# Row tiles streamed ahead of the edge counts, and all seven root blocks beside the groups

**Profiler page.** The page is one execution under the profiler, slowest core; times in us unless marked ns, Lnnn a source line. Parts: engine busy times, 40 slices in busy tenths (PEclk is TensorE's granted clock), DMA queues, the critical chain, the costliest instruction groups (busy, mean ns, idle before and its releaser), DMA issues.

```text
span 1554.8 us, 24446 instructions
## 1 busy us (share of the span) xinstructions
PE 1494.2 (96%) x8678; PEld 852.0 (55%) x8678; DVE 756.0 (49%) x1472; ACT 378.7 (24%) x628; POOL 31.1 (2%) x48
## 2 busy tenths in 40 slices
PE   1499999999999999999999999999999999999998
PEld 1344455555555555555556565656565555556564
DVE  7688865366546637844343424242524232333233
ACT  6778861210111112211111111111120201111110
POOL 2400000000000000000000000000000000000000
PEclk9799999999999999999999999999999999999999
DMA  5100001132223121212020201111201102020100
GB/s 203 48 9 18 25 13 48 59 118 87 73 83 121 57 75 36 60 41 68 21 68 24 64 30 57 36 52 42 62 1 58 47 27 64 10 73 0 46 17 17
DMA packets 97630, 79.97 MB, mean 51 GB/s; under 512 B 5190, under 2 KB 86036, under 8 KB 97568
## 3 DMA queue, kind: packets, MB, share of 16 engines
q1 hardware_dynamic: 88560, 71.47, 15.3%
q10 hardware_dynamic: 9008, 7.68, 1.6%
HBM read 74.79 MB, written 3.84 MB: 51 GB/s over the span
## 4 chain that ended last, share of the span: by engine, by line
PE 95%; DVE 3%; ACT 1%; issue 1%; DMA 0%; SPq 0%; POOL 0%; DVEq 0%; ACTq 0%
PE pair L1598 24%; PE trio L1624 24%; PE trio L1473 13%; PE trio L1542 12%; PE trio L1616 8%; PE trio L1495 5%; PE trio L1442 3%; PE pair L1452 2%; PE trio L1532 1%; PE trio L1479 1%; PE trio L1636 1%; DVE part L957 1%; DVE tile_max L1022 0%; PE trio L1684 0%; ACT h_a L701 0%
## 5 line engine op out<-in xcount | busy, mean ns | idle before, releaser
L1624 PE MATMUL trio<-counts,late 128*128 (+2 forms) x2100 | 371.9, 339 | 0.0
L1624 PEld LDWEIGHTS trio<-counts,late 128*128 (+2 forms) x2100 | 205.3, 98 | 164.3
L1124 DVE SCALAR_TENSOR_TENSOR late<-pair,sc,late 128x384 f16<-128x384 f32 x120 | 74.1, 618 | 292.0 <-ACT late L811 289.9
L1598 PE MATMUL pair<-w_split,h_b 128*128 128x384 f16 (+1 forms) x1260 | 205.7, 326 | 0.0
L1473 PE MATMUL trio<-h_a,w_split 128*128 128x416 f16 x1134 | 204.4, 339 | 0.0
L1542 PE MATMUL trio<-counts,h_b 128*128 128x416 f16 (+3 forms) x1080 | 190.8, 339 | 0.0
L811 ACT ACTIVATE late<-pair,sc 128x384 f16<-128x384 f32 x120 | 69.8, 581 | 448.6 <-PE pair L1598 448.6
L1598 PE MATMUL pair<-w_split,h_a 128*128 128x384 f16 (+1 forms) x1080 | 176.5, 326 | 0.0
L1598 PEld LDWEIGHTS pair<-w_split,h_b 128*128 (+2 forms) x1260 | 126.6, 100 | 78.5
L1294 DVE SCALAR_TENSOR_TENSOR part<-trio,sc,inv 128x416 f32<-128x416 f32 (+1 forms) x105 | 68.4, 652 | 199.8 <-PE trio L1624 197.4
L1473 PEld LDWEIGHTS trio<-h_a,w_split 128*128 128x128 f16 x1134 | 109.4, 97 | 87.3
(11 more groups left out here) (201 smaller groups left out, 1090.6 us busy)
## 6 DMA issues: line engine op xcount, KB each, us to landing
w_split<-in_L_gnn_w_rel_dram SPq DMA_DIRECT2D x42, 448.0 KB, 4.0
late<-in_L_gnn_w_rel_dram SPq DMA_DIRECT2D x36, 256.0 KB, 3.2
w_split<-in_L_gnn_w_rel_dram SPq DMA_DIRECT2D x21, 384.0 KB, 3.0
late<-in_L_gnn_w_rel_dram SPq DMA_DIRECT2D x18, 384.0 KB, 3.1
late<-in_L_gnn_w_rel_dram SPq DMA_DIRECT2D x18, 192.0 KB, 2.8
h_b<-in_x_dram SPq DMA_DIRECT2D x6, 576.0 KB
h_b<-in_L_gnn_w_root_dram SPq DMA_DIRECT2D x1, 3136.0 KB, 15.0
w_split<-in_L_gnn_w_root_dram SPq DMA_DIRECT2D x7, 448.0 KB, 3.7
```

Source lines behind the costliest of these rows:

```text
L1124: V.scalar_tensor_tensor(out=lo, in0=pair[0:rows, bank, 0:RELS * P], scalar=c_(l, M_SCALE)[0:rows], in1=hi, op0=ALU.mult, op1=ALU.subtract ...
L1598: last = M.matmul(pair[0:rows, bank, 0:RELS * P], h_in[l][:, ph, k, bass.ds(j * P, rows)], w_split[:, k, pw, 0:RELS, :].rearrange("p m e - ...
L1624: last = M.matmul(trio[:, slot, c, 0:cw], msgs[pm][0:rows, bass.ds(j, 1), r * P:(r + 1) * P].rearrange("p j e -> p (j e)"), counts[0:rows, ...
```

**Old kernel.**

| what | before |
|---|---|
| time, median of 3 runs | 1555.66 us (1555.23 to 1555.89) |
| profiled execution, its own time | 1556.57 us |
| its span in the trace | 1554.8 us |
| TensorE, VectorE, ScalarE, GpSimd busy | 96%, 49%, 24%, 2% |
| VectorE busy in 20:30, 30:40, 40:50, 50:60, 60:70 us | 9.81, 9.66, 5.54, 6.35, 4.24 us |
| TensorE busy in 50:60, 60:70, 70:80, 80:90 us | 6.96, 2.32, 7.66, 10.00 us |
| granted TensorE clock in those four | 0.56, 0.67, 0.57, 1.00 |

**Computes.**

```python
h = jnp.maximum(_layernorm(x), 0.0)                       # 1250 x 768
h = jnp.concatenate([h, node_emb[node_type]], axis=-1)    # 1250 x 896
for w_rel, w_root, b in layers:                           # widths 896, 768, 768
    xw = jnp.einsum('nd,rde->rne', h, w_rel)
    msg = xw[edge_type, src]
    count = segment_sum(one_hot(edge_type, 3), dst)
    msg = msg * where(count > 0, 1 / max(count, 1), 0)[dst, edge_type][:, None]
    h = relu(segment_sum(msg, dst) + h @ w_root + b)
return x + h
```

**Patch.**

- `x` is loaded by the sync queue in three parts, and the root weights in two; the codes of the sources in one transfer for each tile in place of four.
- Row statistics, inverse roots and normalised rows are made in two parts (tiles 0 to 3, and 4 to 9). The transposes go by units of half a row tile (3 transposes, 384 columns) through six banks, in place of six steps over all row tiles.
- The scale of `h` comes from a reduction over a broadcast copy of the embeddings on VectorE; the join across partitions (on GpSimd) for it is gone. The root weights' maximum is taken in seven pieces between the units.
- Count tiles are zeroed at the start: one pair by VectorE, three by ScalarE, one by ScalarE behind the keys.
- The node halves (`h0n`) and the second weight block are split beside the groups, the low halves by VectorE in place of GpSimd. `types_hot` is made by GpSimd in place of VectorE. The two `hot_type` operations stand beside the groups.
- All seven root blocks stand beside the groups.

```diff
-BESIDE = (T[0] - 1) * ROOT_STEPS
+BESIDE = T[0] * ROOT_STEPS
+X_MID = 7
+PARTS = ((0, X_FIRST), (X_FIRST, NODE_TILES))
+UNITS = 2 * NODE_TILES
+UNIT_K = IN_CH // P // 2
+UNIT_BANKS = 6
+MIDDLE = 14
+NODE_AT = (1, 4, 14, 24, 40, 54, 66, 78, 90, 104)
+HOT_AT = (2, 3)
+W_SECOND_AT = 8
...
 GpSimd
-            join(1)
-            pool.tensor_tensor(feats[:, 2, :], feats[:, 2, :], feats[:, 3, :], ALU.add).then_inc(coded, 1)
-            join(2)
-            for j in range(NODE_TILES):
-                pool.wait_ge(h0n_hi, j + 1)
-                pool.tensor_tensor(h0n[0:rows, 1, j, :], x_sb[0:rows, j, :], h0n[0:rows, 0, j, :],
-                                   ALU.subtract).then_inc(h0n_lo, 1)
+            pool.wait_ge(stats_ready, 2)
+            pthen(pool.memset(types_hot, 1.0))
+            for n in range(TYPES):
+                for at in range(n, P, LO_ROW):
+                    pool.tensor_scalar(types_hot[:, 0:NODE_TILES - 1, at], type_n[:, 0:NODE_TILES - 1], float(n), None,
+                                       ALU.is_equal)
...
 ScalarE
-            act.wait_ge(x_normed, NODE_TILES)
-            act.wait_ge(w0_scaled, 1)
-            high_w0(0, own_fill(0, 0))
-            for k in range(FULL):
-                high_node(k)
-                act.wait_ge(h0_ready, k + 1)
-                for c, (c0, cw) in enumerate(H0_CHUNKS):
-                    last = nc.scalar.activation(h_a[:, 0, k, c0:c0 + cw], trio[:, k % 2, c, 0:cw],
-                                                ACT.Relu)
-                last.then_inc(h0_hi, 1)
-            high_w0(1, own_fill(0, 1))
-            for j in range(FULL, NODE_TILES):
-                high_node(j)
-            zero_counts(NODE_TILES - ZERO_TILES)
+            def high_unit(u):
+                act.wait_ge(h0_ready, u + 1)
+                nc.scalar.activation(unit_part(u, 0), unit_sums(u), ACT.Copy).then_inc(h0_hi, 1)
+            roots_of(0)
+            for j in range(X_FIRST):
+                normed(j)
+                for u in range(2 * j - 2, 2 * j):
+                    if u >= 0:
+                        high_unit(u)
+            roots_of(1)
...
+            for j in range(X_FIRST, NODE_TILES):
+                normed(j)
...
             act.wait_ge(rows_kept, 1)
             source_rows(0, 0)
+            high_w0(0, own_fill(0, 0))
...
             for g in range(GROUPS):
-                for t in range(T[0] - 1):
+                if g in NODE_AT:
+                    high_node(NODE_AT.index(g))
+                if g == W_SECOND_AT:
+                    high_w0(1, own_fill(0, 1))
+                for t in range(T[0]):
...
 VectorE
-            for k in range(FULL):
-                dve.wait_ge(h0_hi, k + 1)
-                for c, (c0, cw) in enumerate(H0_CHUNKS):
-                    ins = V.scalar_tensor_tensor(out=h_a[:, 1, k, c0:c0 + cw], in0=trio[:, k % 2, c, 0:cw],
-                                                 scalar=0.0, in1=h_a[:, 0, k, c0:c0 + cw],
-                                                 op0=ALU.max, op1=ALU.subtract)
+            def low_unit(u):
+                dve.wait_ge(h0_hi, u + 1)
+                V.scalar_tensor_tensor(out=unit_part(u, 1), in0=unit_sums(u), scalar=0.0, in1=unit_part(u, 0),
+                                       op0=ALU.max, op1=ALU.subtract).then_inc(h0_lo, 1)
+            then(V.tensor_reduce(c_(0, B1), emb_all, AX.X, ALU.max, apply_absolute_value=True))
+            dve.wait_ge(x_first_in, 16)
+            for j in range(X_FIRST):
+                row_stats(j)
+            dve.wait_ge(squared, 1)
+            V.tensor_tensor(feats[:, 2, :], feats[:, 2, :], low_squares, ALU.add).then_inc(coded, 1)
+            variances(0)
...
+            inverse_roots(0)
+            dve.wait_ge(x_mid_in, 16)
...
+            variances(1)
+            dve.wait_ge(codes_in, 16 * PLACED)
+            low_unit(0)
+            low_unit(1)
+            inverse_roots(1)
+            for u in range(2, 6):
+                low_unit(u)
...
+            low_unit(6)
+            low_unit(7)
+            dve.wait_ge(root_first_in, 16)
+            for k in range(ROOT_FIRST):
+                root_max(k)
...
+            for slot in range(RING):
+                hot_rows(slot, slot)
+            low_unit(18)
+            low_unit(19)
+            dve.wait_ge(types_in, 16 * 2 * TYPES)
+            then(V.memset(hot_type[0:EMB_COLS], 0.0))
...
+                    if g - 2 in NODE_AT:
+                        low_node(NODE_AT.index(g - 2))
...
 TensorE
-            pe.wait_ge(x_normed, NODE_TILES)
-            for k in range(FULL):
-                if k >= 2:
-                    pe.wait_ge(h0_lo, k - 1)
-                for j in range(NODE_TILES):
...
+            def turn_unit(u):
+                j, rows, k0 = unit_of(u)
+                pe.wait_ge(x_normed, j + 1)
+                if u >= UNIT_BANKS:
+                    pe.wait_ge(h0_lo, u - UNIT_BANKS + 1)
+                for k in range(UNIT_K):
+                    last = M.transpose(unit_bank(u)[:, k * P:k * P + rows], x_sb[0:rows, j, (k0 + k) * P:(k0 + k + 1) * P],
+                                       ident[0:rows, 0:rows])
+                last.then_inc(h0_ready, 1)
...
-            for step in range(BESIDE, T[0] * ROOT_STEPS):
-                root_step(step)
...
+            pe.wait_ge(typed, 1)
```

More of the change, by code:

```diff
@@ L147 @@
 END_TILES = ((0, 3), (3, 6), (6, NODE_TILES))
-JOINS = 2 + 2 * RELS + 2 * LAST
+JOINS = 1 + 2 * RELS + 2 * LAST
 def degree_join(r):
-    return 3 + 2 * r
+    return 2 + 2 * r
 def weight_join(l, r=0):
-    return 4 + 2 * r if l == 0 else 1 + 2 * RELS + 2 * l
+    return 3 + 2 * r if l == 0 else 2 * RELS + 2 * l
 def top_join(l):
@@ L177, in group_of, with units_under @@
     return next(g for g in range(GROUPS) if step in steps_beside(g))
+def units_under(c):
+    return 2 * ((CHUNKS[c][0] + CHUNKS[c][1] - 1) // P + 1)
 def x_tiles_under(t):
@@ L348, in gnn_kernel @@
         part_id_i = small[:, 600:601].bitcast(I32)
-        part_id = small[:, 602:603]
+        part_id = part[:, 344:345]
         code_i, sub_i, code_f, sub_f = small[:, 604:605].bitcast(I32), small[:, 605:606].bitcast(I32), small[:, 606:607], small[:, 607:608]
@@ L394, in emb_bank, with unit_bank, unit_of, unit_sums @@
             return (trio[:, 1, 2] if o < T[0] else pair[:, o % 2])[0:EMB_COLS, 0:P]
+        def unit_bank(u):
+            return trio[:, u % UNIT_BANKS // 3, u % 3]
+        def unit_of(u):
+            j, half = divmod(u, 2)
+            rows = P if j < NODE_TILES - 1 else LAST_ROWS
+            return j, rows, UNIT_K * half
+        def unit_sums(u):
+            j, rows, k0 = unit_of(u)
+            return unit_bank(u)[:, 0:UNIT_K * P].rearrange("p (k n) -> p k n", k=UNIT_K)[:, :, 0:rows]
+        def unit_part(u, part_h):
+            j, rows, k0 = unit_of(u)
+            return h_a[:, part_h, k0:k0 + UNIT_K, j * P:j * P + rows]
         def end_pieces(c):
@@ L480, in _, with root_part @@
                          node_type[FULL_ROWS:N].rearrange("(p a) -> p a", a=1)).then_inc(nodes_in, 16)
+            def root_part(k0, k1, semaphore):
+                cols = T[0] * P
+                sp.dma_start(root_rows[:, k0 * cols:k1 * cols].rearrange("p (k e) -> p k e", k=k1 - k0),
+                             w_root1[k0 * P:k1 * P, :].rearrange("(k p) e -> p k e", p=P)).then_inc(semaphore, 16)
+            root_part(0, ROOT_FIRST, root_first_in)
             sp.wait_ge(coded, 2)
@@ L484, in _ @@
                 n = min(PLACES, GP - a * PLACES)
-                for f in range(CODES):
-                    sp.dma_start(codes[a][f:f + CODES * (n - 1) + 1:CODES, :], feats[a * PLACES:a * PLACES + n, f, :]
-                                 ).then_inc(codes_in, 16)
+                sp.dma_start(codes[a][0:CODES * n, :], feats[a * PLACES:a * PLACES + n, :, :]).then_inc(codes_in, 16)
+            root_part(ROOT_FIRST, ROW_TILES, root_rows_in)
             def fill_rows(q, l, m, kt):
@@ L619, in _ @@
                                is_sub.unsqueeze(2).broadcast_to([P, PATTERN_SUBS, P]), ALU.mult).then_inc(pattern_made, 1)
-            join(2)
-            for j in range(NODE_TILES):
-                rows = P if j < NODE_TILES - 1 else LAST_ROWS
-                pool.wait_ge(h0n_hi, j + 1)
-                pool.tensor_tensor(h0n[0:rows, 1, j, :], x_sb[0:rows, j, :], h0n[0:rows, 0, j, :],
-                                   ALU.subtract).then_inc(h0n_lo, 1)
-            for n in range(3, JOINS + 1):
+            pool.wait_ge(nodes_in, 32)
+            pool.wait_ge(stats_ready, 2)
[4 more added lines that the diff above has]
+                                       ALU.is_equal)
+                    ins = pool.tensor_scalar(types_hot[0:LAST_ROWS, NODE_TILES - 1, at:at + 1],
+                                             type_n[0:LAST_ROWS, NODE_TILES - 1:NODE_TILES], float(n), None, ALU.is_equal)
+            ins.then_inc(typed, 1)
+            for n in range(1, JOINS + 1):
                 join(n)
```

(188 more changed lines are left out.)

55 lines of the change are left out of this document (27 added, 28 removed).

**Effect.** The edit saved 0.79% of the run time.

| | before | changed |
|---|---|---|
| time, median | 1555.45 us (1553.33 to 1555.89, 4 runs) | 1542.67 us (1542.08 to 1543.77, 4 runs) |
| profiled span | 1554.8 us | 1542.0 us |
| first count matmul | 72.34 us | 52.35 us |
| first matmul of the degrees | 234.61 us | 222.05 us |
| between the two | 162.3 us | 169.7 us |

The ratio is 0.9921, 95% interval 0.9904 to 0.9939: the kernel is faster by 12.8 us, or 0.8%. The counting loop starts 20.0 us earlier, and 7.4 us of that are given back before the degrees begin. Behind that point the two traces run alike (1320.2 us before, 1320.0 us after).

A forecast was written before the change was run, and what follows sets the result against it. VectorE was taken to bound the opening and TensorE the counting loop from there on. The terms summed as 1555.7 - 11 (opening) + 2 (loop and tail) = 1546.7 us; the prediction was 1546.5 us, range 1541 to 1552.

The forecast's parts named there:

- -11 us for the opening: Stretch before the counting loop: loop start moves from 72.3 us to near 61 us, a gain of about 11 us.
- +2 us for the loop: Counting loop and its tail: 1 us of TensorE stalls plus a bubble of about 1 us before the degrees.
- VectorE as the new bound of the opening: Opening, before the counting loop: VectorE sets its length, with about 38 us of work and some 4 us of waits.
- The opening's size: Opening: VectorE starts at 19, about 38 us of work, some 4 us of waits; loop starts near 61 us.
- the pipelining of the transposes by row tile: Opening: after the change the units pipeline by row tile and the reduction fills waits; no size of its own given.
- Moving the block beside the groups: gain 0, a bubble of about 1 us: Last root block, 57 matmuls, about 10 us: TensorE is full, so gain 0; tail bubble about 1 us before the degrees.
- 1 us of TensorE stalls: Counting loop: node halves, a weight half and type rows give VectorE some 12 us more; 1 us of TensorE stalls.
- The strongest way to slower: Loop, two result banks: node halves on ScalarE delay evictions and TensorE; 20 against 12 gives 1564 us; slower 0.04.

**Why the prediction was right in its sum and wrong in two terms.**

The time was forecast as 1546.5 us (range 1541 to 1552, faster) and came to 1542.67. The direction and the range held. The sum was -11 us for the opening and +2 us for the loop; measured by the first count and the degrees it was -20.0 and +7.4.

- The main cause. The kernel is faster because VectorE, which sets the opening, now starts its statistics 6.4 us earlier and waits only 1.1 us from there to the first count, where it had waited 14.5. Its work there is nearly the same, 36.3 us against 36.5. The first count matmul comes at 52.35 us in place of 72.34.
- "VectorE as the new bound of the opening": right. It is busy 36.30 of 37.41 us.
- The opening's size was the term that missed: "start at 19, about 38 us of work, some 4 us of waits, the loop starts near 61". Measured: start 14.94, work 36.3, waits 1.1, loop at 52.35. Of the 8.65 us that this was off, 4.1 are the start, 2.9 the waits and 1.7 the work. Ahead of the statistics, the chain of the kernel before has 5.32 us of "issue" that end in GpSimd's join across partitions at 18.93 us. The change drops that join, yet the forecast moved the start only from 21.3 to 19, and gave no reason for keeping the rest. With that join alone put back, statistics started at 19.84, the first count at 58.10, and the kernel took 1548.9 us: the join is worth 5 to 6 of the 12.8 us (4.9 at the degrees, 6.3 by the medians).
- What closed the other waits. I named the pipelining of the transposes by row tile first. In the kernel before, VectorE waited 3.7 us for a second join and the weights' split behind it, 5.7 us for ScalarE's evictions of the transposes, and 4.5 us for the zeroing of count tiles. With the transposes held until all tiles were normalised, the first count came only 1.3 us later (time 1544.2 us). Taking the root weights' scale and split ahead of the transposes on top of that, as before the change, cost another 3.3 us (1548.4 us): VectorE waited 3.4 us for the second join. ScalarE's work before the loop (second weight block, four node halves, one zeroing) put back cost 5.5 us at the first count. Together with the join, 5.8 + 1.3 + 3.3 + 5.5 = 15.9 of 20.0 us; counted from each kernel's own start of the statistics the last three are 1.5, 3.9 and 5.9, and the sum 17.0. That these pieces add is assumed, as they were not undone all at once. The remaining 3 to 4 us were not isolated. Before, the transposes ran in six steps through two sets of banks with six node halves between them on ScalarE; that this is where they lie was not tested.
- "Moving the block beside the groups: gain 0, a bubble of about 1 us": the sign and the bubble (1.17 us of idle time) were right, the effect of the block's place was not. With the block alone back behind the groups the kernel took 1539.0 us, 3.6 us less than with it beside. The bubble is the block's alone. The rest goes with the early stop of the next point: with the block beside, the first root chunk ends one group earlier and its eviction meets a node half. Undoing either part alone removes that stop, so the two gains must not be added.
- "1 us of TensorE stalls" for the node halves and the rest: this term was mis-sized most. TensorE waited 4.8 us for evictions in 57 to 215 us, 1.95 of them in one stop at 64.7 us (ScalarE's first root eviction waited for a node half on VectorE, and the windows' evictions stood behind it), and behind that stop the granted clock averaged 0.65 over 9.4 us, about 3.3 us more (0.35 x 9.4). With the first two node halves made before the loop the stop and the low clock were gone and the kernel took 1539.2 us. By the busy and clock rows, the 7.4 us split into 4.2 us more idle time of TensorE inside the loop (5.1 against 0.9), the 1.2 us bubble and about 2.2 us of clock, which is 7.6, 0.2 more than measured (clock: 1 less the granted clock, times the stretch, summed over the low stretches: 5.3 us after, 3.1 before).
- The strongest way to slower named a mechanism that did act, evictions held up on ScalarE with only two banks, and priced it at 1 us in each of ten cases and as much again for VectorE's share, 20 us. Measured were five waits of 4.8 us in all, two of them stops of 1.95 and 1.43 us. The second, at 117 us, has a node half, a weight half and a root eviction one behind another on ScalarE.

The errors have opposite signs (9.0 us too little gain, 5.4 us too little cost), which is why the total is close: that it came within 4 us is in part luck, and the sum was better than its terms.

The Trainium skill, "TensorE: Matmul & The Clock Gate", section "Part 1: The HAM clock gate", says that the throttled state is the default and that activity releases it; the traces agree, at the start of the loop (a granted clock of 0.66 from 52.35 to 58 us, then 1.00 to 62 us) and behind the stop (0.65 from 66.6 to 76 us, then 1.00 to 100 us).

**What to carry to other kernels.**

When a wait in the chain is labelled "issue" and ends in another engine's operation, find out whether that operation's input was there; here it was, for 5.3 us that no busy row shows, and dropping the operation gave most of them back. Before pipelining a stage, look for work that can fill the wait instead: seven reductions of 7.05 us in all did nearly all that the streaming was for. And work moved off a start-up path into a loop that TensorE fills is not free: check each eviction that waits for another engine's result, since one stop of 2 us in the first groups cost more in clock than in waiting, and a whole tail moved into the loop gave back 5.3 of the 5.5 us that it had gained. With two of its node halves left ahead of the loop and the rest moved, the gain was kept: the degrees came 5.7 us earlier than with the whole tail ahead of the loop.

**What the runs showed of the hardware.**

In several kernels GpSimd's join across partitions ran late behind ordinary GpSimd work, though its input was there. Its rows are, in this order, the first and the second join of the kernel before, and the join of the run whose transposes were held until all tiles were normalised (idle time of GpSimd before the join in brackets):

```profile
18.93 0.37 POOL L592 PARTITION_ALL_REDUCE few<-few  x1 [9.62 <-issue]
...
45.78 0.37 POOL L592 PARTITION_ALL_REDUCE few<-few  x1 [6.73 <-issue]
```

```profile
42.45 0.37 POOL L648 PARTITION_ALL_REDUCE few<-few  x1 [5.88 <-issue]
```

In the kernel before, the input of the first join was complete at 13.6 us and that of the second at 43.8, so the joins ran 5.3 and 2.0 us behind their inputs. In the run with the transposes held, the maxima were complete at 38.7 us, the last ordinary operation ended at 36.6, and the join still ran only at 42.45; with the weights' scale and split ahead of the transposes as well, the gap was 6.09 us. In the changed kernel the input came 7.6 us behind the last ordinary operation, and the join ran within 0.3 us of it. The Trainium skill, "GPSIMD Engine Reference", section 2.1 "Instruction dispatch", says that the first call to a freshly loaded kernel pays an instruction load of approximately 6 us that no profiled instruction shows. The gaps of 5.88 and 6.09 us agree with it in size; that they are this load is not shown. The 9.62 us of the first join in the kernel before is longer, and its second join, which calls the same operation again behind ordinary work, has a gap of 6.73 us; no run here shows what makes up either.
